# Eight multiply-and-sum instructions with an accumulator output for one product and one sum, in a graph attention kernel

### What does this kernel compute?

```python
q = (x @ Wq + bq).reshape(n, H, DK)
k = (x @ Wk + bk).reshape(n, H, DK)
v = (x @ Wv + bv).reshape(n, H, DK)
logits = jnp.einsum('ehd,ehd->eh', q[rows] * scale, k[cols]) + att_bias
row_max = jax.ops.segment_max(logits, rows, num_segments=n)
p = jnp.exp(logits - row_max[rows])
denom = jax.ops.segment_sum(p, rows, num_segments=n)
y = jax.ops.segment_sum((p / denom[rows])[:, :, None] * v[cols], rows, num_segments=n)
out = y.reshape(n, H * DK) @ Wo + bo
```

### Which lines change?

`pr` no longer makes the whole product: it makes the first four of eight instructions, each of which multiplies the 64 columns of one head and writes their sum through `accum_out`. `rd` makes the other four, and stands in the same step as `pr` of its tile, where the sum of the tile before stood. `expand_q` waits for `rd` of tile t - 2 in place of `pr`. The wait for the transpose of an earlier block (`s_x2`) moves from `rd` to `pr`.

```diff
+            def dots(t, h0, h1_):
+                for h in range(h0, h1_):
+                    k = Kr(t)[:, 64 * h:64 * h + 64]
+                    ins = e.scalar_tensor_tensor(k, QB[t % 2][:, 64 * h:64 * h + 64], 1.0, k, ALU.mult, ALU.mult,
+                                                 accum_out=Lr[t // 16 % 2][:, t % 16, h:h + 1])
+                return ins
+
             def pr(t):
                 q.wait_ge(s_q1, t + 1)
                 q.wait_ge(s_kv[t % 8], 16 * (t // 8 + 1))
-                e.tensor_tensor(Kr(t), QB[t % 2], Kr(t), ALU.mult).then_inc(s_pr, 1)
+                q.wait_ge(s_x2, t // 16 - 1)
+                dots(t, 0, 4).then_inc(s_pr, 1)
 
             def rd(t):
-                q.wait_ge(s_pr, t + 1)
-                q.wait_ge(s_x2, t // 16 - 1)
-                e.tensor_reduce(Lr[t // 16 % 2][:, t % 16, :], Kr(t).rearrange("p (h d) -> p h d", d=64), AX.X, ALU.add).then_inc(s_rd, 1)
+                dots(t, 4, 8).then_inc(s_rd, 1)
...
-                if at == 0:
-                    rd(s - 1)
...
-                if 1 <= s < T and at != 0:
-                    rd(s - 1)
+                if s < T:
+                    rd(s)
...
             def expand_q(t):
...
-                q.wait_ge(s_pr, t - 1)
+                q.wait_ge(s_rd, t - 1)
```

### What does the profiler show before the change?

The page is one execution under the profiler, slowest core; times in us unless marked ns, Lnnn a source line. Parts: engine busy times, 40 slices in busy tenths (PEclk is TensorE's granted clock), DMA queues, the critical chain, the costliest instruction groups (busy, mean ns, idle before and its releaser), DMA issues.

```text
span 3386.7 us, 50546 instructions
## 1 busy us (share of the span) xinstructions
PE 2965.5 (88%) x11485; PEld 1732.4 (51%) x11610; DVE 2891.4 (85%) x8827; ACT 2207.6 (65%) x7734; POOL 2206.9 (65%) x2509
## 2 busy tenths in 40 slices
PE   6898888888887369999999999999999999889998
PEld 4554544544554135555555555555555555445554
DVE  9897777777776379999999999999999999867776
ACT  6332222222221059999999999999999999934443
POOL 0377777777777557777777777777777777511110
PEclk9898888888898689999999999999999999999999
DMA  6343333333332688878888887888888888411121
GB/s 205 81 135 102 106 107 100 102 101 107 104 104 67 224 287 256 253 253 254 256 257 254 257 259 252 258 258 253 257 256 252 257 256 259 145 66 69 68 70 55
DMA packets 258890, 615.16 MB, mean 182 GB/s; under 512 B 69451, under 2 KB 80023, under 8 KB 258338
## 3 DMA queue, kind: packets, MB, share of 16 engines
q0 software_dynamic: 144832, 443.72, 41.5%
q1 hardware_dynamic: 107414, 155.39, 15.1%
q10 hardware_dynamic: 6348, 12.80, 1.1%
HBM read 550.28 MB, written 61.49 MB: 181 GB/s over the span
## 4 chain that ended last, share of the span: by engine, by line
POOL 26%; DVE 25%; issue 20%; PE 14%; DMA 8%; ACT 3%; DVEq 2%; another core or an unknown queue 1%; ACTq 0%; SPq 0%; POOLq 0%
POOL rec_scratch L617 22%; DMA big<-kv_scratch,small 8%; DVE big L1374 6%; PE banks L1920 5%; DVE small L1272 5%; DVE big L1266 5%; PE banks L1949 4%; POOL big L638 3%; ACT big L799 3%; POOL small L645 2%; DVE big L992 2%; PE banks L1963 1%; PE banks L1874 1%; PE banks L1823 1%
## 5 line engine op out<-in xcount | busy, mean ns | idle before, releaser
L799 ACT ACTIVATE big<-big,small 128x65 f32<-128x65 f32 x6656 | 1625.9, 339 | 4.8
L638 POOL DMA_INDIRECT big<-kv_scratch,small x832 | 842.8, 1013 | 405.6 <-DVE small L1272 285.7
L617 POOL DMA_INDIRECT rec_scratch<-big,small x782 | 770.0, 985 | 340.4 <-issue 237.9
L1874 PE MATMUL banks<-big,small 128*128 128x260 f32 x3328 | 898.4, 393 | 96.1 <-POOL small L645 42.7
L1823 PE MATMUL banks<-big,small 128*128 x1664 | 876.5, 609 | 30.7 <-DMA big<-q_scratch 12.0
L1874 PEld LDWEIGHTS banks<-big,small 128*128 128x128 f32 x3328 | 597.4, 190 | 534.4 <-ACT big L799 243.0
L1374 DVE SCALAR_TENSOR_TENSOR big<-big,loS,banks 128x520 f32 x832 | 611.4, 735 | 20.2 <-PE banks L1874 18.6
L1731 PE MATMUL banks<-big 128*128 128x512 f32 (+1 forms) x1176 | 609.5, 666 | 19.5 <-DVE big L982 19.5
L1266 DVE TENSOR_TENSOR big<-banks,big 128x512 f32<-128x512 f32 x832 | 558.6, 671 | 43.9 <-PE banks L1823 25.7
L645 POOL TENSOR_SCALAR small<-iotaF,small 128x128 f32<-128x128 f32 x832 | 524.3, 630 | 54.1 <-PE banks L1874 28.2
L1272 DVE TENSOR_REDUCE small<-big 128x8 f32<-128x512 f32 x832 | 548.4, 664 | 0.0
(11 more groups left out here) (257 smaller groups left out, 2742.1 us busy)
## 6 DMA issues: line engine op xcount, KB each, us to landing
rowR<-lo_rows SPq DMA_DIRECT2D x97, 256.0 KB
big<-src_rows SPq DMA_DIRECT2D x97, 256.0 KB, 3.6
big<-in_x_dram SPq DMA_DIRECT2D x96, 256.0 KB, 2.8
big<-kv_scratch,small POOLq DMA_INDIRECT x832, 5.2
rec_scratch<-big,small POOLq DMA_INDIRECT x782
kv_scratch<-big SPq DMA_DIRECT2D x48, 260.0 KB
q_scratch<-big SPq DMA_DIRECT2D x48, 256.0 KB
kv_scratch<-big SPq DMA_DIRECT2D x48, 256.0 KB
```

Of the source, the lines that this page charges most:

```text
L617: e.indirect_dma_start(recd, bass.IndirectOffsetOnAxis(ap=ridx[:, c % 4, j:j + 1], axis=0), rec[:, 8 * c + j, :], None).then_inc(s_sc[c % ...
L638: e.indirect_dma_start(KV[:, vat(t):vat(t) + YW + D], None, KVd, bass.IndirectOffsetOnAxis(ap=recB[b_ % 4][:, t % 16, 9:10].bitcast(i32), ...
L799: ins = e.activation(heads(Vr(t), h, h + 1), heads(Vr(t), h, h + 1), ACT.Copy, scale=ph[:, h:h + 1])
L1874: ins = e.matmul(YB[t % 2][:, i, :], oh[t % 4], Vr(t)[:, 260 * i:260 * i + 260], start=True, stop=True)
```

### How long did it take before?

| | before |
|---|---|
| time, median of 3 | 3393.04 us |
| the profiled execution: its time, its span | 3388.5 us, 3386.7 us |
| TensorE (PE) busy | 2965.5 us, 88% |
| VectorE (DVE) busy | 2891.4 us, 85%, 8827 instructions |
| ScalarE (ACT) busy | 2207.6 us, 65% |
| GpSimd (POOL) busy | 2206.9 us, 65% |
| product, L1266 | 832 times, mean 671 ns |
| sum, L1272 | 832 times, mean 664 ns |
| update of the sums, L1374 | 832 times, mean 735 ns |
| scaling of V on ScalarE, L799 | 6656 times, mean 339 ns |

### Faster or slower?

Faster: a run takes 1.1% less time than it did.

| | before | after |
|---|---|---|
| time, median of 5 | 3391.49 us (3387.93 to 3396.01) | 3351.67 us (3351.5 to 3356.83) |
| ratio | | 0.9893, 95% interval 0.9882 to 0.9905 |
| the profiled execution: time, span | 3388.5 us, 3386.7 us | 3356.83 us, 3355.0 us |
| VectorE busy, instructions | 2891.4 us, 8827 | 2865.1 us, 20475 |
| ScalarE busy | 2207.6 us | 2197.6 us |

The kernel became 39.8 us faster, about 1.1%. The gain lies in the tile loop. From the first update of the sums to the last one the traces show 1227.8 to 2975.2 us before and 1231.7 to 2942.3 us after, so 1747.4 us became 1710.6 us.

A forecast was written before the change was run, and what follows sets the result against it. VectorE was taken to bound the tile loop, with ScalarE close behind; its 58 us gain was capped by ScalarE's 26 us of idle time, about 18 us counted, giving 3375 us, range 3363 to 3408 us.

The forecast's parts named there:

- That VectorE binds and ScalarE follows closely: Tile loop: VectorE busy 498.36 of 500 us, ScalarE 492.63, so time saved on VectorE pays only until ScalarE is full.
- That one new instruction takes 0.14 us and eight take 1.12 us: VectorE's dots: eight short instructions replace 1.19 us of product and sum, gaining 0.07 us per tile, 58 us in all.
- The feared 0.16 us per instruction: Strongest way to end slower: eight dots take 1.28 us, adding 75 us, to 3468 us; slower by over 0.2% had chance 0.23.
- That ScalarE leaves only 26 us, of which about 18 would be had: Tile loop: ScalarE's idle 7.37 of 500 us, 26 us over 1757 us, caps the gain; about 18 us counted.
- the further deduction of 8 us for block boundaries: ScalarE in the tile loop: some of its 26 us slack is still lost at block boundaries, leaving about 18 us.
- That the earlier release of the gather's buffer would not set the pace: Gather into the ring: the sum ends one step earlier and releases the buffer earlier; no effect on the pace expected.
- That the expansion of Q keeps time in hand although it waits longer for its bank: Expansion of Q now waits for the second half of the dots, with more than a tile's time still in hand.

### Why the time fell by more than the prediction said

The prediction was 3375 us (3363 to 3408), faster by about 18 us; the kernel was faster by 39.8 us. The direction was right. The main cause of the outcome is that VectorE, which set the pace of the tile loop, needs less time per tile in two ways: its eight dots hold it for 1.16 us where product and sum held it for 1.19 us, and it waits 5.6 us for gathered rows over the span where it waited 17.7 us. Both together bring the loop from 2.112 to 2.064 us per tile, which is as fast as ScalarE can go (2.066 us, read from its own timeline). Over 832 tiles this is 40 us.

1. *That VectorE binds and ScalarE follows closely* held. With VectorE's product and sum cut to 48 of 64 columns in the old kernel, the time fell to 3357.09 us and no further.

2. *That one new instruction takes 0.14 us and eight take 1.12 us* was nearly right. They take 1.16 us from start to start, 0.145 us each, so the saving is about 0.035 us per tile and not 0.07 us, some 30 us in all instead of 58. The accumulator reads are hidden, as forecast: they start together with the next instruction and add 0.01 us at most. The feared 0.16 us per instruction did not occur.

3. *That ScalarE leaves only 26 us, of which about 18 would be had* is the step that failed. It took ScalarE's room from its idle time, 7.37 of 500 us. The idle time starts where a record ends, but an unstalled ScalarE starts its next instruction 0.10 us before that. Each stall thus hides up to another 0.10 us. ScalarE's busy time shows the size of it: 1177.97 us for 568 tiles before, 1196.64 us for 581 after, 2.074 and 2.060 us per tile for the same instructions, and the 0.014 us between them are 12 us over 832 tiles, just what 26 us falls short of 38. Read from start to start, the floor is 33.05 us per 16 tiles, or 2.066 us per tile, and the room is (2.112 - 2.066) x 832 = 38 us. The old kernel relieved on VectorE and the changed kernel both do 582 tiles in the same 1200 us and so reach this floor; the further deduction of 8 us for block boundaries was not due, for in the stretch measured ScalarE waits nowhere for its copies after the change. The Trainium skill, "ScalarE: Activation LUTs", section "What ACT_TABLE_LOAD costs", says that back-to-back ACTIVATEs overlap by about 93 ns; the trace agrees with 0.10 us.

4. *That the earlier release of the gather's buffer would not set the pace* failed as well. A gather waits for the dots of five tiles back. In the old order the sum came one step late, and from there to the product of the gathered tile lay three steps and one update of the sums, about 3 x 2.11 + 0.66 = 7.0 us; GpSimd's part takes 1.0 us and the landing 5.2 us at the median and up to 9.4 us over the span (up to 7.6 us between 1400 and 2600 us). Now there is a step more, 2.06 us. VectorE's waits for gathered rows fell from 17.7 us to 5.6 us over the span. With the release alone put back to about where it was, the changed kernel took 3375.71 us: about 22 of the 40 us are lost (24 by the times, 21 by the ratios to before), and what is left gives 14 us (10 to 21). The prediction's 3375 us is thus the time of the change without its earlier release; that the two agree is chance, for the forecast came from the wrong cap. The two shares are not independent: with shorter dots and the old release, VectorE meets a late gather more often (20 waits instead of 14, 21.0 us instead of 17.7). That accounts for about 3 us of the gap between those 14 us and the 30 us of step 2; the rest of the gap is not traced to a wait.

5. *That the expansion of Q keeps time in hand although it waits longer for its bank* held in effect. VectorE shows no wait for that matmul between 1400 and 2600 us after the change. The time in hand did run out on the other side: TensorE waits 19.8 us in 36 places for the dots to leave the bank, about once per block, where it showed no such wait before. None of it reached VectorE.

After the change two engines are full at once. With ScalarE's scalings alone cut to 49 of 65 columns the time was 3349.0 us, with VectorE's dots alone cut to 48 of 64 columns 3352.91 us, and with both cuts 3270.62 us.

What stays open is what the earlier release is worth with the old product and sum. The one order tried for it, with the update of the sums between product and sum, took 3442.52 us: TensorE then waited 63.0 us of 1200 for the moved update (26.4 before) and VectorE was idle for 22.6 us (7.2 before), and whether these waits are the whole loss is not shown. Nor did a run put back the later wait of the expansion of Q by itself.

### What carries over to other kernels?

Read how much room the second-fullest engine has from start to start over a stretch in which it does not wait, and not from its idle time: where records overlap, every stall hides the overlap as well. When a change finishes an operand earlier, look up which earlier tile a transfer really waits for and compare that lead with the slowest landing; with a lead of 7 us and landings of up to 9.4 us one step more was worth about half of the gain. A cut on one of two full engines measures as nothing, so cut both before saying what binds.

### What did the runs show of the hardware?

- Eight multiply-and-sum instructions of 64 columns with an accumulator output hold VectorE for 1.16 us, less than a product and a sum over 512 columns (1.19 us), in float32 with Q in PSUM. The Trainium skill, "VectorE: DVE Perf Modes", section "Rules for kernel authors", advises for chained operations to minimize their count and not to fuse for performance; here 16 records in place of two were the cheaper form, and the measurement decides.
- An accumulator read has a record of 0.08 us, but where another instruction follows it adds 0.01 us at most (starts 0.09 us apart with it, 0.08 us apart without it, over 16 columns).
- ScalarE's next instruction starts 0.10 us before the record of the last one ends, so that a stall of 0.25 us in the trace cost 0.34 us.
- With 10,570 records in 1200 us, 18 per tile and over four times the 2,377 of before, VectorE showed idle time of 1.2 us in 1200 (1198.83 us busy): handing it so many short instructions cost nothing that the trace shows.
